# A macaron block on one core: preparation and four dense stages written as one block of straight code, in pairs of tiles

## The chip, the core and the metric

The kernel runs on one core of one Trainium2 chip. The metric is the time of one execution in microseconds (us); lower is better. The engines are named as the profile names them: PE (TensorE matmuls), PEld (its weight loads), DVE (VectorE), ACT (ScalarE), POOL (GpSimd) and SP (SyncE, which here only issues transfers).

## The reference, cut to what is computed

x has 2 x 1024 tokens of 512 numbers. Six residual layers follow each other, each on a layer-normalised copy of x:

```python
x = x + 0.5 * lora_ffn(norm(x))      # base @ W.T + b, plus 8 experts of rank 16, the best two of 8 weighted by softmax
x = x + sparse(norm(x))              # W masked by 32 x 32 blocks, plus bias
x = x + 0.5 * lora_ffn(norm(x))      # the same weights as the first
x = x + 0.5 * bin_ffn(norm(x))       # w = wscale * sign(W) + wbias, no bias
x = x + attention(norm(x))           # 32 heads of 16, rotary, causal
x = x + 0.5 * bin_ffn(norm(x))       # the same weights as the fourth
```

All matrix products keep nearly full precision: each factor is split into a rounded part (hi) and its rest (lo), and three products of parts are summed.

## The kernel before, in words

The program is a row of blocks; every engine reaches the end of one before any starts the next. `prepare_weights` loads the weights, splits and transposes three of them (`LORA_FFN`, `SPARSE`, `BIN_FFN`), the expert matrices and the block mask. `dense_stages(BEFORE)` runs four dense layers. `project_qkv`, `attention` and a second `dense_stages` (output projection and the last `BIN_FFN`, tag `end`) follow. x stays in SBUF all the time as 16 tiles of 128 tokens.

In `dense_stages` a tile T (counted through the stages) takes these steps. DVE: `bn_stats` and `bn_aggr` (L492, L497). POOL: variance plus eps, to the power -1/2 (L456, L457). DVE: normalise to `xn` (L505). PE: four transposes into one of two `xt_bank` (L346). ACT: rounded copy `xt_hi`, in a LORA stage also the unrounded `xt_sum` (L415, L414). DVE: `xt_lo` (L509). PE: twelve matmuls into one of two `y_bank` (L371 to L373). DVE: add to x (L547). POOL adds the stage's bias to x ahead of that (L466), if the stage has one: LORA and SPARSE do, BIN doesn't.

A LORA tile has a second chain: PE `experts_down` (L355), DVE copies the eight logits, takes the best two and their places (L520, L562, L569, L526), ACT one exponential (L430), DVE the two gates and their spread over the experts (L528 to L533) and `hw` (L535); PE transposes it (L363), ACT and DVE split it (L425, L514), and PE adds the experts' part with three matmuls (L380 to L382).

The order on every engine is written by hand, one tile a turn, and `over_tiles` runs the middle ten tiles of a stage as a hardware loop. In one turn PE does `experts_down` of T, the transpose of `hw` of T-1, the transposes of tile T+2, the matmuls of T, the experts' part of T-1. Side work: the twelve splits of the attention weights (`side_chunks`, L439 on ACT and L474 on POOL) are done two a tile in the first two and last four tiles of the SPARSE stage. The queue of SP carries the big loads, ACT's the small ones; SP holds x back until the expert matrices have landed:

```python
            sp.wait_ge(s_lora, 96)
            ...
                sp.dma_start(g.x[:, t:t + 4, :], x[:, t:t + 4, :]).then_inc(g.x_loaded[t // 4], 16)
```

`project_qkv` runs its two halves as a loop of two rounds; since both rounds have the same code, the second transposes four tiles more than there are.

Of the kernel before, what the change touches and what calls it, by code (L numbers as in the profile page):

```python
# [17 lines left out]
P = 128  # L18
# [15 lines left out]
LEAD = 4  # L34


class Steps:


    def __init__(self, sem):  # L40
        self.sem, self.base, self.off = sem, 0, 0

    def step(self, ins):
        self.off += 1
        ins.then_inc(self.sem, 1)

    def wait(self, eng):

        at_least(eng, self.sem, self.base + self.off)
# [5 lines left out]
    def enter(self, i, per):  # L55
        self.start = self.base + self.off
        self.per = per
        self.base, self.off = i * per + self.start, 0

    def leave(self, rounds):  # L60
        assert self.off == self.per, (self.off, self.per)
        self.base, self.off = self.start + rounds * self.per, 0


def over_tiles(eng, kinds, tile, steps=None, per=None):


    rounds = (TILES - LEAD) // 2 - 1
    for s in range(len(kinds)):
        for t in (0, 1):  # L70
            tile(s, t, s * TILES + t, t % 2)
        with eng.Fori(0, rounds) as i:
            if steps:
                steps.enter(i, per[kinds[s]])
            for p in (0, 1):
                tile(s, i * 2 + (2 + p), i * 2 + (s * TILES + 2 + p), p)
            if steps:
                steps.leave(rounds)
        for t in range(TILES - LEAD, TILES):
            tile(s, t, s * TILES + t, t % 2)  # L80


def neighbour(kinds, s, t, k):

    if not isinstance(t, int):
        return s, t + k
    n = s * TILES + t + k
    return (n // TILES, n % TILES) if 0 <= n < len(kinds) * TILES else None


def at_least(eng, sem, value):

    if not isinstance(value, int) or value > 0:
        eng.wait_ge(sem, value)


def prepare_weights(nc, ins, g):


    with ExitStack() as ctx:  # L100
        def sb(name, shape, dt=F32):
            return ctx.enter_context(nc.sbuf_tensor(name, shape, dt))

        def sem(name):
# [12 lines left out]
        wscale = sb("wscale", [P, KC])
        wbias = sb("wbias", [P, KC])
        bank = [ctx.enter_context(nc.psum_tensor(f"wbank{i}", [P, D], F32)) for i in range(6)]
        mask_bank = ctx.enter_context(nc.psum_tensor("mask_bank", [P, D], F32))  # L120
        small_bank = ctx.enter_context(nc.psum_tensor("small_bank", [P, KC, P], F32))

        s_const, s_base, s_lora, s_mask, s_bin = (sem(n) for n in (
            "const_loaded", "base_loaded", "lora_loaded", "mask_loaded", "bin_loaded"))
        s_ident, s_sparse_in, s_signs = sem("squares_loaded"), sem("sparse_loaded"), sem("signs_ready")
        s_sums, s_onmap, s_sparse, s_scaled = sem("mask_sums"), sem("mask_map"), sem("sparse_ready"), sem("bin_ready")
        s_tr, s_hi, s_lo, s_small, s_small_out = (sem(n) for n in (
            "w_transposed", "w_hi", "w_lo", "lora_transposed", "lora_copied"))
        s_own = sem("prep_vector_own")
        block = ctx.enter_context(nc.Block())  # L130
        order = (LORA_FFN, SPARSE, BIN_FFN)

        @block.sync
        def _(sp):
            def chunked(name):
                return ins[name].rearrange("(c p) k -> p c k", p=P)

            sp.dma_start(g.ident[:], ins["ident"]).then_inc(s_ident, 16)
            sp.dma_start(nat[LORA_FFN], chunked("L0_ffn_W_base")).then_inc(s_base, 16)
            sp.dma_start(mask[:], chunked("L0_attn_mask")).then_inc(s_mask, 16)  # L140
            sp.dma_start(nat[SPARSE], chunked("L0_attn_weight")).then_inc(s_sparse_in, 16)
            sp.dma_start(nat[BIN_FFN], chunked("L1_ffn_weight")).then_inc(s_bin, 16)

            sp.wait_ge(s_lora, 96)
            x = ins["L0_attn_data"].rearrange("b (t p) d -> p (b t) d", p=P)
            for t in range(0, TILES, 4):
                sp.dma_start(g.x[:, t:t + 4, :], x[:, t:t + 4, :]).then_inc(g.x_loaded[t // 4], 16)

        @block.scalar
        def _(act):  # L150
            act.dma_start(same_block[:], ins["same_block"]).then_inc(s_ident, 16)
            act.dma_start(nat_a[:], ins["L0_ffn_A"].rearrange("e r k -> (e r) k")).then_inc(s_lora, 16)
            act.dma_start(nat_router[:], ins["L0_ffn_W_router"]).then_inc(s_lora, 16)
            for c in range(KC):
                act.dma_start(nat_b[:, c, :, :], ins["L0_ffn_B"][:, c * P:(c + 1) * P, :].rearrange("e o r -> o e r")).then_inc(s_lora, 16)
            act.dma_start(wscale[:], ins["L1_ffn_wscale"].rearrange("(c p) o -> p (c o)", p=P), allow_slow_non_contiguous=True).then_inc(s_bin, 16)
            act.dma_start(wbias[:], ins["L1_ffn_wbias"].rearrange("(c p) o -> p (c o)", p=P), allow_slow_non_contiguous=True).then_inc(s_bin, 16)
            act.dma_start(g.triangle_in[:], ins["triangle"]).then_inc(s_const, 16)
            act.dma_start(g.iota[:], ins["iota"].partition_broadcast(P)).then_inc(s_const, 16)
            act.dma_start(g.bias[LORA_FFN][:], ins["L0_ffn_b_base"].partition_broadcast(P)).then_inc(s_const, 16)  # L160
            act.dma_start(g.bias[SPARSE][:], ins["L0_attn_bias"].partition_broadcast(P)).then_inc(s_const, 16)

            for n, kind in enumerate(order):
                for c in range(KC):
# [87 lines left out]
def dense_stages(nc, g, kinds, tag, out=None):  # L252
# [3 lines left out]
    with ExitStack() as ctx:  # L256
# [188 lines left out]
        def _(pool):  # L445
# [930 lines left out]
```

## Time and profile before

| | us |
|---|---|
| median of 3 runs (lowest to highest) | 1199.02 (1198.98 to 1200.05) |
| the profiled execution, its own time | 1200.04 |
| the profiled execution, span of the trace | 1198.3 |
| PE busy, share of the span | 1060.7 (89%) |
| DVE busy | 835.0 (70%) |
| ACT busy | 504.2 (42%) |
| POOL busy | 263.6 (22%) |

The span runs from the first to the last instruction of the trace; the time of the execution is 1.7 us longer, for what lies around it. Busy shares are averages over stages with different limits, so the question for each stage is which wait ends last there. The name of an instruction is its line in the kernel's file, its engine, and what it writes `<-` what it reads; in brackets stands the idle time of the engine just before it and what ended it.

### The profile page before, as it was taken

The page shows a single profiled execution, that of the slowest core. Times are in us where ns is not written, and L with a number is a line of the kernel's source. Part 1 is how long each engine was busy: PE and PEld are TensorE (multiplying, and loading weights), DVE is VectorE, ACT ScalarE, POOL GpSimd, SP SyncE. Part 2 cuts the span into 40 slices and gives each one's busy share as a digit, 9 for nine tenths or more (in the row PEclk, how much of TensorE's full clock was granted, in tenths as well). Part 3 has the DMA queues.
Part 4 walks back from the last instruction along what each step waited for, and adds up shares of the span by engine and source line. Part 5 has one row for each costly group of instructions (what it writes and reads, how often), then busy time and mean ns, then how long its engine had stood idle before and what let it go on. Part 6 is the DMA issues. An engine that isn't in the chain of part 4 may idle for free. (4 is left out here: it accounts for less than half of the span.)

```text
span 1198.3 us, 19825 instructions
## 1 busy us (share of the span) xinstructions
PE 1060.7 (89%) x6878; PEld 687.8 (57%) x6878; DVE 835.0 (70%) x1504; ACT 504.2 (42%) x1090; POOL 263.6 (22%) x413
## 2 busy tenths in 40 slices
PE   1788898888988999907799999999999999998998
PEld 1677676767777878802344444444444444436887
DVE  2788888889765667647577777777777777603575
ACT  1322213222112333300456666666676666672111
POOL 1232378323213656531000000000000000000021
PEclk9899999999998999955899999999999999998999
DMA  9400000000000323354333323233344443000012
GB/s 274 157 0 0 1 1 0 1 0 1 1 5 31 104 82 88 96 105 88 54 55 46 54 42 51 48 47 46 50 55 55 55 54 55 1 1 1 0 52 90
DMA packets 46008, 58.28 MB, mean 49 GB/s; under 512 B 12136, under 2 KB 24808, under 8 KB 45936
## 3 DMA queue, kind: packets, MB, share of 16 engines
q1 hardware_dynamic: 39360, 55.27, 22.9%
q10 hardware_dynamic: 6576, 2.06, 1.1%
q8 instruction: 45, 0.74, 0.3%
q14 instruction: 27, 0.22, 0.1%
HBM read 40.13 MB, written 16.78 MB: 47 GB/s over the span
## 5 line engine op out<-in xcount | busy, mean ns | idle before, releaser
L1241 DVE TENSOR_REDUCE att_part_max<-att_ring 128x2 f32<-128x1024 f32 (+3 forms) x384 | 355.1, 956 | 121.0 <-PE att_ring L1067 74.2
L1170 ACT ACTIVATE att_probs<-att_scores 128x512 f32<-128x512 f32 (+3 forms) x768 | 330.4, 498 | 195.4 <-PE att_scores L1099 157.0
L1067 PE MATMUL att_ring<-att_k_rows,att_q_rows 96*128 96x512 bf16 (+3 forms) x768 | 212.6, 341 | 48.3 <-DVE att_ident_b L1233 30.3
L1096 PE MATMUL att_scores<-att_q_rows,att_k_rows 99*128 99x512 bf16 (+3 forms) x768 | 217.9, 330 | 6.3 <-DMA att_q_rows<-att_neg_turned 3.8
L1112 PE MATMUL att_o<-att_probs,att_v_rows 128*32 128x512 f32 (+3 forms) x1536 | 157.9, 498 | 0.9 <-ACT att_probs L1170 0.7
L1096 PEld LDWEIGHTS att_scores<-att_q_rows,att_k_rows 99*128 99x128 bf16 x768 | 74.9, 98 | 127.4 <-ACT att_probs L1170 78.3
L1067 PEld LDWEIGHTS att_ring<-att_k_rows,att_q_rows 96*128 96x128 bf16 x768 | 69.3, 100 | 128.2 <-DVE att_part_max L1241 52.0
L1070 PE MATMUL att_ring<-att_ident_b,att_triangle 128*128 128x128 bf16 x512 | 106.6, 227 | 0.0
L1202 POOL TENSOR_TENSOR att_neg_parts<-att_neg,att_one 128x32 bf16<-128x32 f32 x16 | 4.0, 251 | 465.0 <-DVE att_neg L1246 465.0
L1099 PE MATMUL att_scores<-att_ident_b,att_triangle 128*128 128x128 bf16 x512 | 102.4, 221 | 0.0
L371 PE MATMUL ffn_y_bank<-w_hi,ffn_xt_lo 128*128 128x512 f32 x192 | 80.0, 417 | 0.7 <-DVE x L547 0.4
L373 PE MATMUL ffn_y_bank<-w_hi,ffn_xt_hi 128*128 128x512 f32 x192 | 76.1, 396 | 0.0
L372 PE MATMUL ffn_y_bank<-w_lo,ffn_xt_hi 128*128 128x512 f32 x192 | 75.9, 395 | 0.0
L415 ACT CAST ffn_xt_hi<-ffn_xt_bank 128x512 fp32r<-128x512 f32 x64 | 37.7, 589 | 79.3 <-PE ffn_y_bank L373 79.3
L1112 PEld LDWEIGHTS att_o<-att_probs,att_v_rows 128*32 128x32 f32 x1536 | 33.6, 108 | 50.7 <-issue 27.1
L1070 PEld LDWEIGHTS att_ring<-att_ident_b,att_triangle 128*128 128x128 bf16 x512 | 51.9, 101 | 11.0 <-issue 0.6
L509 DVE TENSOR_TENSOR ffn_xt_lo<-ffn_xt_bank,ffn_xt_hi 128x512 fp32r<-128x512 f32 x64 | 43.9, 686 | 18.3 <-ACT ffn_xt_hi L415 18.1
L415 ACT CAST end_xt_hi<-end_xt_bank 128x512 fp32r<-128x512 f32 x32 | 18.8, 586 | 86.8 <-PE end_y_bank L373 82.2
L1099 PEld LDWEIGHTS att_scores<-att_ident_b,att_triangle 128*128 128x128 bf16 x512 | 50.6, 99 | 5.4
L456 POOL TENSOR_TENSOR ffn_var_eps<-ffn_mean_var,ffn_eps 128x1 f32<-128x1 f32 x64 | 12.6, 197 | 172.3 <-DVE ffn_mean_var L497 172.3
L505 DVE TENSOR_SCALAR ffn_xn<-x,ffn_mean_var,ffn_rstd 128x512 f32 (+1 forms) x64 | 40.0, 625 | 13.0 <-DVE ffn_top L562 6.6
L509 DVE TENSOR_TENSOR end_xt_lo<-end_xt_bank,end_xt_hi 128x512 fp32r<-128x512 f32 x32 | 22.1, 692 | 37.1 <-ACT end_xt_hi L415 37.1
(165 smaller groups left out, 1931.5 us busy)
## 6 DMA issues: line engine op xcount, KB each, us to landing
att_q_rows<-q_parts SPq DMA_DIRECT2D x96, 128.0 KB, 4.4
att_k_rows<-k_parts SPq DMA_DIRECT2D x90, 128.0 KB, 7.1
q_parts<-qkv_parts SPq DMA_DIRECT2D x48, 128.0 KB, 2.3
k_parts<-qkv_parts SPq DMA_DIRECT2D x48, 128.0 KB, 2.3
x<-in_L_attn_data SPq DMA_DIRECT2D x4, 1024.0 KB, 11.9
out<-x SPq DMA_DIRECT2D x16, 256.0 KB, 2.1
v_then_o<-in_L_ffn_W_base SPq DMA_DIRECT2D x1, 1024.0 KB, 6.3
mask_in<-in_L_attn_mask SPq DMA_DIRECT2D x1, 1024.0 KB, 9.6
```

What stands on the lines that cost most here:

```text
L371: nc.tensor.matmul(y_bank[p][:], xt_lo[p][:, c, :], g.w_hi[k][:, c, :], start=(c == 0), stop=False)
L372: nc.tensor.matmul(y_bank[p][:], xt_hi[p][:, c, :], g.w_lo[k][:, c, :], start=False, stop=False)
L373: last = nc.tensor.matmul(y_bank[p][:], xt_hi[p][:, c, :], g.w_hi[k][:, c, :], start=False, stop=(c == KC - 1 and not lora[s]))
L415: nc.scalar.copy(xt_hi[p][:], xt_bank[p][:]).then_inc(hi_ready, 1)
L509: nc.vector.tensor_tensor(xt_lo[p][:], xt_bank[p][:], xt_hi[p][:].bitcast(F32), ALU.subtract).then_inc(lo_ready, 1)
L1067: last = nc.tensor.matmul(bank[:, s, 0:w], q_rows[buf][0:ROWS, h, i * P:(i + 1) * P], k_rows[buf][0:ROWS, h, half * D:half * D + w], start ...
L1070: last = nc.tensor.matmul(bank[:, s, w - P:w], triangle[:, 0, :], ident_b[:], start=False, stop=True)
L1096: last = nc.tensor.matmul(bank[:, 0:z - a], k_rows[buf][0:ROWS + 3, h, j * P:(j + 1) * P], q_rows[buf][0:ROWS + 3, h, a:z], start=True, st ...
L1099: last = nc.tensor.matmul(bank[:, 0:P], triangle[:, 1, :], ident_b[:], start=False, stop=True)
L1112: last = nc.tensor.matmul(o_bank[32 * h:32 * h + 32, a - half * D:z - half * D], v_rows[buf][:, j, h, :], probs[t % NPROB][:, h, 0:z - a], ...
L1170: nc.scalar.activation(probs[t % NPROB][:, h, 0:z - a], scores[n % NSCORE][:, 0:z - a], ACT.Exp, scale=float(HD) ** -0.5).then_inc(exped, 1)
L1241: nc.vector.tensor_reduce(part_max[:, :, hp, i, half], bank[:, :, 0:w], AX.X, ALU.max).then_inc(ring_done, 1)
```

## The change

`prepare_weights` is gone; the four stages of `BEFORE`, their preparation and the loads are one block. There are no hardware loops in `dense_stages` and `project_qkv` any more: every tile is written out. The order is by pairs of tiles (q, with T = 2q).

- The transposes form one row of jobs: the first weight (four jobs `w`), experts' down matrix `a`, router `r`, tiles 0 and 1; then in each pair tile T+2, the pair's side jobs, tile T+3. Job j uses `xt_bank[j % 2]`, so its transposes wait until DVE has finished job j-2. Side jobs are the experts' up matrix `b` in pair 0, and two chunks of the SPARSE weight in each of pairs 3 and 4, of the BIN weight in pairs 5 and 6. The mask is summed by DVE at the end of pair 1 and applied at the end of pair 2; the signs and the scaling of BIN are in pairs 2 and 3. The splits of the attention weights are one a pair in pairs 9 to 20.
- Normalising goes from DVE to ACT: `Identity` with scale 1/sigma and bias -mean/sigma, for which POOL makes a third small value, `shift`. The output projection's tiles are transposed straight from where attention left them, without the copy (L502).
- The gates of two tiles are made at once, with 2 x 2 x 8 numbers per row in place of 2 x 8; `hw` and its transposes, split and parts likewise, 256 columns at a time.
- Three `y_bank`, three pairs of `xt_hi`/`xt_lo`, four `xn`, eight sets of statistics; the statistics run six tiles ahead (`AHEAD`), not four.
- SP issues the first weight, half of x, mask, SPARSE weight, a quarter of x, BIN weight and the last quarter with no wait between them.
- `project_qkv` leaves out the four tiles too many.

The core of the diff (the helpers that are only renumbered are left out; all these lines are added):

```diff
+    NX, NY, NN, NS = 3, 3, 4, 8
+    AHEAD = 6
+    LAST = len(kinds) * TILES
+    PAIRS = LAST // 2
...
+            first_jobs = [("w", LORA_FFN, c) for c in range(KC)] + [("a",), ("r",)]
+            side_jobs[0] = [("b",)]
+            for n, k in enumerate((SPARSE, BIN_FFN)):
+                for c in range(KC):
+                    side_jobs[3 + 2 * n + c // 2].append(("w", k, c))
+            SUMS, MASKED, SIGNED, SCALED = 1, 2, 2, (2, 3)
+            FIRST_SPLIT = 9
+            split_at = {FIRST_SPLIT + u: u for u in range(3 * KC)}
...
+            mine = [("x", 2 * q + 2)] * (2 * q + 2 < LAST) + side_jobs[q] + [("x", 2 * q + 3)] * (2 * q + 3 < LAST)
...
+                sp.dma_start(nat[LORA_FFN], chunked("L0_ffn_W_base")).then_inc(s_base, 16)
+                load_x(0)
+                load_x(1)
+                sp.dma_start(mask[:], chunked("L0_attn_mask")).then_inc(s_mask, 16)
+                sp.dma_start(nat[SPARSE], chunked("L0_attn_weight")).then_inc(s_sparse_in, 16)
+                load_x(2)
+                sp.dma_start(nat[BIN_FFN], chunked("L1_ffn_weight")).then_inc(s_bin, 16)
+                load_x(3)
...
+            def transpose(j):
+
+                what = jobs[j]
+                bank = xt_bank[j % 2]
+                at_least(pe, lo_ready, j - 1)
...
+            def project(T):
+
+                k = kind(T)
+                pe.wait_ge(lo_ready, at["x", T] + 1)
+                at_least(pe, x_done, T - NY + 1)
...
+            for q in range(PAIRS):
+                T = 2 * q
+                if is_lora(T):
+                    experts_down(T)
+                    experts_down(T + 1)
+                later = pair_jobs[q]
+                if is_lora(T - 1) and not is_lora(T):
+                    transpose(later[0])
+                    later = later[1:]
+                if is_lora(T - 1):
+                    experts_up(T - 2)
+                    experts_up(T - 1)
+                if len(later) == len(pair_jobs[q]):
+                    for j in later[:1]:
+                        transpose(j)
+                    later = later[1:]
+                project(T)
+                for j in later:
+                    transpose(j)
+                project(T + 1)
+                if is_lora(T):
+                    transpose_hw(q)
+                if ins is not None and q == SUMS:
+                    pe.wait_ge(s_sums, KC)
+                    pe.wait_ge(x_done, T)
+                    nc.tensor.matmul(y_bank[(T + 2) % NY][:, 0:NBLK], same_block[:], block_sum[:], start=True, stop=True).then_inc(s_onmap, 1)
...
+            def normalise(T):
...
+                nc.scalar.activation(xn[T % NN][:], g.x[:, T % TILES, :], ACT.Identity,
+                                     bias=shift[T % NS][:], scale=rstd[T % NS][:]).then_inc(xn_ready, 1)
...
+                    at_least(act, multiplied, T - NX + 1)
...
+                for c in range(KC):
+                    act.dma_start(nat_b[:, c, :, :], ins["L0_ffn_B"][:, c * P:(c + 1) * P, :].rearrange("e o r -> o e r")).then_inc(s_b, 16)
+                act.dma_start(g.bias[SPARSE][:], ins["L0_attn_bias"].partition_broadcast(P)).then_inc(s_late, 16)
+                act.dma_start(wscale[:], ins["L1_ffn_wscale"].rearrange("(c p) o -> p (c o)", p=P), allow_slow_non_contiguous=True).then_inc(s_late, 16)
+                act.dma_start(wbias[:], ins["L1_ffn_wbias"].rearrange("(c p) o -> p (c o)", p=P), allow_slow_non_contiguous=True).then_inc(s_late, 16)
+                act.dma_start(g.triangle_in[:], ins["triangle"]).then_inc(s_late, 16)
+            for j in range(len(first_jobs)):
+                round_job(j)
+            for T in range(2):
+                normalise(T)
+            for T in range(2):
+                round_job(at["x", T])
+            for T in range(2, 4):
+                normalise(T)
+            for q in range(PAIRS):
+                T = 2 * q
+                if is_lora(T - 1):
+                    round_hw(q - 1)
+                if is_lora(T):
+                    ratios(q)
+                for n, j in enumerate(pair_jobs[q]):
+                    round_job(j)
+                    if n == 0:
+                        normalise(T + 4)
+                normalise(T + 5)
...
+                own.then_wait(pool, nc.gpsimd.tensor_scalar(var_eps[r][:], mean_var[r][:, 1:2], EPS, None, ALU.add))
+                own.then_wait(pool, nc.gpsimd.tensor_tensor(rstd[r][:], var_eps[r][:], neg_half[:], ALU.pow))
+                nc.gpsimd.tensor_scalar(shift[r][:], mean_var[r][:, 0:1], rstd[r][:], -1.0, ALU.mult, ALU.mult).then_inc(rstd_ready, 1)
...
+                inverse_deviation(T + AHEAD)
+                add_bias(T)
+                inverse_deviation(T + AHEAD + 1)
+                add_bias(T + 1)
...
+                own.then_wait(dve, nc.vector.tensor_copy(top_atf[:], top_at[p][:, :, 0:2]))
+                own.step(nc.vector.tensor_tensor(chosen[:], g.iota[:].rearrange("p (i k e) -> p i k e", i=2, k=2),
+                                                 top_atf[:].unsqueeze(3).broadcast_to((P, 2, 2, E)), ALU.is_equal))
...
+                own.then_wait(dve, nc.vector.tensor_scalar(total[:], ratio[p][:], 1.0, None, ALU.add))
+                own.then_wait(dve, nc.vector.reciprocal(gate[:, :, 0], total[:]))
+                own.then_wait(dve, nc.vector.tensor_tensor(gate[:, :, 1], gate[:, :, 0], ratio[p][:], ALU.mult))
+                own.then_wait(dve, nc.vector.tensor_tensor(weight[:], chosen[:], gate[:].unsqueeze(3).broadcast_to((P, 2, 2, E)), ALU.mult))
+                own.then_wait(dve, nc.vector.tensor_tensor(share[:], weight[:, :, 0, :], weight[:, :, 1, :], ALU.add))
+                at_least(dve, hwt_ready, n - 1)
+                nc.vector.scalar_tensor_tensor(hw[p][:], ra_bank[p][:, :, E:E + ER].rearrange("p i (e r) -> p i e r", e=E), LORA_SCALE,
+                                               share[:].unsqueeze(3).broadcast_to((P, 2, E, RANK)),
                                                ALU.mult, ALU.mult).then_inc(hw_ready, 1)
...
+                dve.wait_ge(hw_ready, n + 1)
...
+            for q in range(PAIRS):
+                T = 2 * q
+                if is_lora(T - 1):
+                    rest_of_hw(q - 1)
+                elif T:
+                    add_to_x(T - 1)
+                later = pair_jobs[q]
+                if is_lora(T):
+                    statistics(T + AHEAD, 2)
+                    best_two(q)
+                    gates(q)
+                    if is_lora(T - 1):
+                        add_to_x(T - 2)
+                        add_to_x(T - 1)
+                    for j in later[:1]:
+                        finish_job(j)
+                else:
+                    for j in later[:1]:
+                        finish_job(j)
+                    if is_lora(T - 1):
+                        add_to_x(T - 2)
+                        add_to_x(T - 1)
+                    statistics(T + AHEAD, 2)
+                    add_to_x(T)
+                for j in later[1:]:
+                    finish_job(j)
+                if ins is not None and q == SUMS:
+                    block_sums()
+                if ins is not None and q == MASKED:
+                    apply_mask()
...
+                    if N + SUPER < TILES:
+                        round_x(N + SUPER, n + SUPER)
```

## Rows read from the trace of the kernel before

**Rows 1.** Stretches: PE, PEld, DVE, ACT, POOL busy, PE clock, DMA share, GB/s.

```profile
0.00:49.65 49.65, 17.73 (x82) 16.04 (x83) 21.41 (x35) 12.10 (x21) 6.99 (x18) 0.93 0.75 235
49.65:57.10 7.45, 7.24 (x39) 6.08 (x39) 6.80 (x26) 1.93 (x5) 2.39 (x5) 1.00 0.43 162
57.10:142.70 85.60, 74.32 (x393) 61.05 (x393) 77.69 (x252) 22.39 (x55) 27.75 (x43) 1.00 0.00 0
142.70:214.20 71.50, 65.82 (x314) 52.07 (x313) 58.05 (x120) 19.69 (x37) 53.39 (x68) 0.98 0.00 1
214.20:300.10 85.90, 73.38 (x393) 60.80 (x392) 76.49 (x250) 22.40 (x55) 26.11 (x42) 1.00 0.00 0
300.10:355.44 55.34, 53.50 (x257) 42.70 (x255) 37.92 (x76) 9.06 (x16) 10.58 (x26) 1.00 0.00 0
209.78:213.20 3.42, 3.42 (x10) 2.66 (x10) 3.21 (x15) 0.29 (x1) 1.15 (x4) 0.54 0.02 5
```

**Rows 2.** Instructions in order of time, one LORA tile, PE.

```profile
84.23 0.33 PE L363 MATMUL ffn_hw_bank<-identity,ffn_hw 128*128 128x128 f32 x1 [0.85 <-DVE ffn_hw L535]
84.42 0.63 PE L346 MATMUL ffn_xt_bank<-identity,ffn_xn 128*128 128x128 f32 x4
84.92 0.47 PE L371 MATMUL ffn_y_bank<-w_hi,ffn_xt_lo 128*128 128x512 f32 x1
...
87.76 0.40 PE L380 MATMUL ffn_y_bank<-up_hi,ffn_hwt_lo 128*128 128x512 f32 x1
...
88.45 1.09 PE L355 MATMUL ffn_ra_bank<-router_and_down,ffn_xt_sum 128*128 128x136 f32 x8
```

**Rows 3.** The same tile's gates on DVE, and POOL beside them.

```profile
87.51 0.16 DVE L497 BATCH_NORM_AGGREGATE ffn_mean_var<-ffn_stats 128x2 f32<-128x6 f32 x1
...
87.83 0.19 POOL L456 TENSOR_TENSOR ffn_var_eps<-ffn_mean_var,ffn_eps 128x1 f32<-128x1 f32 x1 [4.21 <-DVE ffn_mean_var L497]
88.10 0.55 POOL L457 TENSOR_TENSOR ffn_rstd<-ffn_var_eps,ffn_neg_half 128x1 f32<-128x1 f32 x1
...
88.61 1.30 DVE L532 TENSOR_SCALAR ffn_share<-expert_numbers,ffn_top_atf,ffn_gate 128x8 f32<-128x8 f32 x1
88.62 1.27 POOL L466 TENSOR_TENSOR x<-x,bias_ffn 128x512 f32 x1
```

**Rows 4.** Instructions in order of time, just after the SPARSE stage.

```profile
205.30 2.66 POOL L474 TENSOR_TENSOR w_lo_v<-v_then_o,w_hi_v 128x512 fp32r<-128x512 f32 x2
...
205.81 0.96 DVE L526 CAST ffn_top_atf<-ffn_top_at 128x2 f32<-128x2 uint32 x1
...
209.09 0.33 PE L363 MATMUL ffn_hw_bank<-identity,ffn_hw 128*128 128x128 f32 x1 [3.43 <-DVE ffn_hw L535]
```

**Rows 5.** Groups by line and shape: busy us, mean ns of one, idle before.

```profile
L509 DVE TENSOR_TENSOR ffn_xt_lo<-ffn_xt_bank,ffn_xt_hi 128x512 fp32r<-128x512 f32 x64 | 43.9, 686 | 18.3 <-ACT ffn_xt_hi L415 18.1
L415 ACT CAST ffn_xt_hi<-ffn_xt_bank 128x512 fp32r<-128x512 f32 x64 | 37.7, 589 | 79.3 <-PE ffn_y_bank L373 79.3
L492 DVE BATCH_NORM_STATS2 ffn_stats<-x 128x6 f32 x40 | 27.6, 689 | 4.0 <-DVE ffn_logits L520 4.0
...
L547 DVE SCALAR_TENSOR_TENSOR x<-ffn_y_bank,x 128x512 f32 x40 | 26.9, 672 | 0.0
...
L729 PE MATMUL qkv_xt_bank<-identity,qkv_xn 128*128 128x128 f32 x80 | 14.1, 306 | 7.1 <-DVE qkv_xn L810 7.1
```

**Rows 6.** The head: ACT's and SP's queues, ACT's and PE's first work.

```profile
2.35 12.69 ACTq L155 DMA_DIRECT2D nat_b<-in_L_ffn_B  x4
...
19.96 1.28 ACT L167 ACT_TABLE_LOAD   x1 [19.96 <-issue]
...
49.65 0.48 PE L371 MATMUL ffn_y_bank<-w_hi,ffn_xt_lo 128*128 128x512 f32 x1
```

**Rows 7.** Transfers from 10 to 14 us: packets of SP's queue (q1), of ACT's (q10).

```profile
q1 hardware_dynamic: 687, 1.37, 96.6%
q10 hardware_dynamic: 687, 0.04, 14.3%
```

More of the change, by code:

```diff
@@ L53, in then_wait @@
         self.wait(eng)
[L55 to L80, printed above, removed]
@@ new lines, in is_lora, with is_normed, lora_before, normed_before @@
+        def is_lora(T):
+            return 0 <= T < LAST and kind(T) == LORA_FFN
+        def is_normed(T):
+            return T < LAST and kind(T) != OUT_PROJ
+        def lora_before(T):
+            return sum(1 for k in range(T) if is_lora(k))
+        def normed_before(T):
+            return sum(1 for k in range(T) if is_normed(k))
+        def biased_before(T):
+            return sum(1 for k in range(T) if kind(k) in g.bias)
+        has_lora = LORA_FFN in kinds
+        stats = [sb(f"stats{p}", [P, 6]) for p in range(4)]
@@ L296, in dense_stages @@
+            chosen = sb("chosen", [P, 2, 2, E])
+            weight = sb("weight", [P, 2, 2, E])
+            share = sb("share", [P, 2, E])
+            logits = [sb(f"logits{p}", [P, 2, E]) for p in range(2)]
+            hw = [sb(f"hw{p}", [P, 2, E, RANK]) for p in range(2)]
+            hwt_hi = [sb(f"hwt_hi{p}", [P, 2, P], F32R) for p in range(2)]
+            hwt_lo = [sb(f"hwt_lo{p}", [P, 2, P], F32R) for p in range(2)]
         mv_ready, rstd_ready, xn_ready, xt_ready, hi_ready, lo_ready = (sem(n) for n in (
@@ new lines, in _ @@
+            for j in range(len(first_jobs)):
[17 more added lines that the diff above has]
+                normalise(T + 5)
+                if ins is not None and q == SIGNED:
+                    act.wait_ge(s_bin, 16)
+                    for c in range(KC):
+                        nc.scalar.activation(signs[:, c, :], nat[BIN_FFN][:, c, :], ACT.Sign).then_inc(s_signs, 1)
+                if q in split_at:
+                    u = split_at[q]
@@ L482, in _, with statistics @@
             own = Steps(own_vector)
-            def statistics(s, t, T, p):
-                if normed[s]:
-                    if s:
+            def statistics(first, count):
+                Ts = [T for T in range(first, first + count) if is_normed(T)]
+                for T in Ts:
+                    if T >= TILES:
                         dve.wait_ge(x_done, T - TILES + 1)
-                    elif out is None and isinstance(t, int):
-                        for quarter in {0: (0,), LEAD: (1,), LEAD + 1: (2, 3)}.get(t, ()):
-                            dve.wait_ge(g.x_loaded[quarter], 16)
-                    own.step(nc.vector.bn_stats(stats[p][:], g.x[:, t, :]))
@@ L539, in add_to_x @@
-            def add_to_x(s, t, T, p):
-                if lora[s]:
-                    dve.wait_ge(y_ready, T + experts_before(s) + 1)
+                    elif ins is not None and T % 4 == 0:
+                        dve.wait_ge(g.x_loaded[T // 4], 16)
+                    at_least(dve, mv_ready, normed_before(T) - 3)
+                    own.step(nc.vector.bn_stats(stats[T % 4][:], g.x[:, T % TILES, :]))
+                if Ts:
+                    own.wait(dve)
+                for T in Ts:
+                    at_least(dve, rstd_ready, normed_before(T) - NS + 1)
+                    nc.vector.bn_aggr(mean_var[T % NS][:], stats[T % 4][:]).then_inc(mv_ready, 1)
@@ L1329, in program @@
         attention(nc, g)
[L1330 removed]
+        dense_stages(nc, g, (OUT_PROJ, BIN_FFN), "end", out=out)
 def rotation_tables():
```

694 lines of the change are left out of this document (302 added, 392 removed).

## The prediction, made before the change was built or run

> **What bounds the kernel now.** I read the stretches first, cut at the steps of the work: start to the first tile's matmuls, tiles 0 and 1, the rest of the first LORA stage, the SPARSE stage with two LORA tiles behind it, the rest of the second LORA stage, the BIN stage [rows 1]. Two things stand out. Nothing of the 49.65 us ahead of the first tile overlaps the stages. And PE is busy all but 1.8 of 55.3 us in the BIN stretch, but lacks 11.3 of 85.6 and 12.5 of 85.9 in the LORA ones: the change can win there and in the head, hardly in BIN. The timeline of one LORA tile names the wait: PE idles 0.85 us until DVE's `hw` [rows 2]. On DVE the last step of the gates, L532, takes 1.30 us; it began at 88.61, POOL's bias add ran from 88.62 to 89.89 [rows 3]. So the tile is a chain through DVE, stretched by POOL; a LORA tile costs 85.60/14 = 6.11 us.
>
> **PE's floor for a LORA pair.** By the starts in [rows 2]: three matmuls of 512 columns in 0.69 us, so 24 in 5.52; experts' part 2 x 0.69; `experts_down` 2 x 1.09; four transposes 0.5, twice; `hw`'s two, 0.3. Sum 10.4 us against 12.2.
>
> **Does DVE's chain still decide?** Normalising leaves DVE for ACT, where 512 columns take about 0.6 [rows 5]; ACT's pair is six evictions at 0.59 or less, two normalisings and two exponentials, some 5 us of PE's 10.4, so it is hidden; uncovered it would be 1.2 a pair. DVE's pair: statistics 2 x (0.69 + 0.17), adds 2 x 0.67, rests 2 x 0.69, twelve small steps at 0.2 (L497's 0.16 and a wait), `hw` and its rest at 0.4 each (half a tile's work, between nothing and 0.69) [rows 3, 5]: 7.6 us, below PE. But the order matters. Count from the start of `hw`'s transposes: split and rest until 1.3, statistics until 2.8, then logits, best two and places until about 4.0. POOL starts its add 0.95 after `bn_aggr` ended [rows 3]; `shift` adds 0.19 to 0.55 (L456, L457), I take 0.27 with its wait. So the first bias add runs from 4.0 to 5.2, in the middle of the gates, the second from 6.3 to 7.6. The first stalls DVE by 0.7 to 1.1; `hw` is done at 6.5 to 7.0, the add of tile T-2 at 7.2 to 7.7. PE needs that add (third `y_bank`) at 0.3 + 2.18 + 1.38 + 0.5 + 2.76 + 0.5 = 7.6. A pair then takes 10.4 to 10.6: I take 10.5.
>
> Which steps can be stalled? In the trace a cast of two numbers took 0.96 beside POOL's split of a weight [rows 4], and L532 waited out a whole add [rows 3]; I count every step of the gates that reads SBUF alone as exposed, and the instructions on PSUM as not. The Trainium skill (SBUF — State Buffer, Who interferes with whom) says that a DVE instruction in a two-port mode, or with two SBUF inputs beside a GpSimd instruction that reads SBUF, takes the pair of ports shared with GpSimd, and that whichever starts first holds it for its whole duration. By that rule the cast, `chosen`, the product, `weight` and `share` are exposed, as both rows say; a pair without any stall would be 10.4, which makes the sum -26.3.
>
> **The sum, part by part** (times of the changed kernel in its own span).
>
> 1. Head. ACT must issue all its loads before it computes. Before, its four `nat_b` issues held it 12.69 us, and its first work came at 19.96 + 1.28 [rows 6]. While SP's queue has work, the two queues move one packet each in turn, 687 and 687 in 4 us, so 172 per us [rows 7]. Before, x stood behind `nat_b`; now SP has eight loads of 1 MB queued from the start, at 1.37 MB in 4 us some 24 us of work, and `nat_b`'s 4096 packets (4 x 128 x 8 rows of 16 numbers) plus the 1280 behind them (one bias, `wscale`, `wbias`, triangle: 128 + 512 + 512 + 128) crawl at 172 per us. ACT starts at 21.3 at best, at about 27 at worst (when SP's queue has run dry); I take 25, nearer the worst because everything on ACT stands behind those packets. The skill (DMA: Bandwidth & Descriptors, Queues, rings and completion order) says that each engine alternates between its queue rows packet by packet; the trace agrees, 687 to 687. From ACT's start: four weight chunks through two banks (two rounds of 0.59 + 0.69 + a slow 0.7, 4.5 us), statistics of two tiles 1.6, POOL 1.3, two normalisings and the rounds of two tiles 4.2, third normalising, transposes: 13.2. First tile's matmuls at 38.2, not 49.65: **-11.4**.
> 2. Pair 0. DVE makes four more statistics (3.4 us) ahead of the first gates; only behind those it finishes tile 2, whose bank PE needs before tile 1's matmuls. PE idles 3.4 us. After 3.43 us idle it ran a stretch of 3.42 us at 0.54 granted, nearly the lower level of 1.2 GHz [rows 1, 4]: +1.6. In all 11.8 for 7.45: **+4.3**.
> 3. Pairs 1 to 7. Seven times 10.5 is 73.5. Block sums (2.3 of DVE, with PE waiting for them and DVE for PE) +1.4, the mask +0.7. In pairs 3 to 6 two weight jobs stand between tiles T+2 and T+3: the second needs the bank of T+2, which DVE empties only after both adds at about 8.7, and T+3 needs the first's; tile T+1's matmuls start at 9.7, not 7.6: +2.1 each, 8.4. Sum 84.0 for 85.6: **-1.6**.
> 4. SPARSE and pair 16. PE's floor is 6.5 a pair (24 x 0.23 and 8 transposes). But here each add to x waits for POOL's bias add, POOL adds only after the rstd of tile T+6, that needs DVE's statistics of T+6, and these stand behind the add of T-1 in DVE's queue. Round that circle: POOL 0.95 + 0.27 + 1.27 + 1.06 + 1.27 = 4.8, add 0.67, rest 0.69, two statistics 1.38, `bn_aggr` 0.16: 7.7 us a pair, so DVE and POOL bind, not PE. Seven such and a start of 5.2, then POOL 4.8, add and statistics 2.2, pair 16's gates 3.7, +1.6 for a low clock: 71.5, which wipes out what the old stage lost to splits at its end (3.43 idle and more): **0.0**.
> 5. Second LORA stage, pairs 17 to 23: 7 x 10.5 = 73.5 for 85.90: **-12.4**. The splits on POOL (1.4) fall behind its adds.
> 6. BIN has no bias, so no circle: PE's 54 for 55.34: **-1.3**.
> 7. `project_qkv`: 20 tiles are transposed [80 matmuls, rows 5], 16 needed; 4 x 0.5 = **-2.0** (0 to 4 x 0.7, the busy time of a tile, 14.1/20). The `end` block loses one copy ahead of its first transposes, **-0.5** (0 to -0.7). Attention is unchanged.
>
> Sum: **-24.9**. On the profiled execution (1200.04) that gives 1175.1; its time is 1.0 above the median of the runs, so on 1199.0 I predict **1174**.
>
> **Rivals.**
> - *Two bias adds hit.* If DVE is 0.2 us later or POOL 0.2 earlier than I count, `share` meets the second add at 6.3: `hw` at 8.2, add at 8.9, pair 11.9. Over 14 pairs +20: 1194. For it: L532 loses whole adds. Against: between POOL's adds lie 1.06 us, and DVE needs about 1.0 for what is left. The skill's rule on who holds the shared ports (above) is what would make this an all-or-nothing loss.
> - *Less waiting than counted.* The circle in SPARSE doesn't bind, since PE takes 6.5 there (-8), or weight jobs find free banks (-8), or ACT starts at 21.3 (-3.7): one or two of these give about 1162. Against: the orders in the code leave no other way.
> - *Slower: the low clock stays.* Idle stretches of 1.2 us a SPARSE pair and 2 a weight pair, and a head of scattered matmuls, might keep the granted clock at 1.2 GHz, as after the 3.43 idle. At that level a SPARSE pair takes 12.9 in place of 7.7, +5.2; from five such pairs on the gain of 25 is gone, eight give 1216. Against: with 0.85 idle in each LORA tile the clock was 1.00, and after the 3.43 idle the low stretch ended at 213.2 [rows 1, 2].
> - *No net change*: the gains are eaten by a mixture of these; nothing in the profile singles that out.
>
> **How the numbers follow.** Forecast 0.56 (own range 1166 to 1183: head 3.7 either way, pairs 10.4 to 10.9), two adds 0.17, less waiting 0.16, low clock 0.06, no change 0.03, smaller slips between it and the forecast 0.02. The range from 1158 to 1196 holds the first three but for their edges. Faster by over 0.2% (about what a measurement can tell) 0.91, within it 0.03, slower 0.06.
>
> **What would show it.** Right: ACT's first cast at 24 to 26 us; first tile's matmuls near 38; in LORA pairs one of `chosen` to `share` at 0.7 to 1.2 us and PE's idle there below 0.3; SPARSE pairs of 7.7 with PE at 85% and adds waiting for POOL; pairs 3 to 6 near 12.6. Wrong: `share` at 1.2 us with pairs near 12, SPARSE pairs at 6.5, a low clock in any whole stage, or an ACT that starts before 22.

## The result and the profile after

The changed kernel takes **1171.33 us** (median of 4 runs, 1171.02 to 1172.44) where the kernel before took 1199.53 in the same runs: a ratio of 0.9766, 95% interval 0.9749 to 0.9783. Forecast were 1174 and a range of 1158 to 1196. The profiled execution took 1171.07 us, its span is 1169.3 (before 1200.04 and 1198.3), so the span fell by 29.0.

The windows view of the kernel after, cut at the steps that the prediction used. The columns are those of [rows 1]; the clock stands ahead of the DMA share.

```profile
core 0: us, PE busy (x) PEld busy (x) DVE busy (x) ACT busy (x) POOL busy (x), PEclk, DMA share, GB/s
0.00:45.69 45.69, 11.18 (x53) 9.62 (x53) 9.17 (x21) 8.66 (x13) 4.62 (x18) 1.00 0.67 213
45.69:53.58 7.89, 6.77 (x36) 5.36 (x35) 5.49 (x22) 4.41 (x9) 6.82 (x14) 1.00 0.01 2
53.58:134.10 80.52, 75.06 (x427) 62.82 (x426) 63.48 (x185) 36.55 (x73) 38.57 (x62) 1.00 0.11 40
134.10:202.86 68.76, 63.11 (x313) 50.39 (x311) 35.86 (x76) 26.43 (x43) 46.24 (x73) 1.00 0.00 1
202.86:205.98 3.12, 0.00 (x2) 0.01 (x1) 2.85 (x13) 3.12 (x8) 2.85 (x5) 0.90 0.00 0
205.98:209.37 3.39, 3.39 (x18) 3.39 (x19) 3.07 (x7) 1.51 (x3) 2.77 (x4) 0.58 0.02 5
209.37:276.93 67.56, 67.56 (x378) 57.22 (x377) 51.72 (x164) 31.67 (x64) 37.85 (x60) 1.00 0.00 1
276.93:330.43 53.50, 53.01 (x257) 42.76 (x255) 29.08 (x52) 17.15 (x27) 10.54 (x30) 1.00 0.00 1
```

Set against [rows 1] and the forecast's terms (us):

| stretch | before | forecast | measured | change forecast | change measured |
|---|---|---|---|---|---|
| head, to the first tile's matmuls | 49.65 | 38.2 | 45.69 | -11.4 | -4.0 |
| pair 0 | 7.45 | 11.8 | 7.89 | +4.3 | +0.4 |
| pairs 1 to 7 (LORA) | 85.60 | 84.0 | 80.52 | -1.6 | -5.1 |
| SPARSE and pair 16 | 71.50 | 71.5 | 71.88 | 0.0 | +0.4 |
| pairs 17 to 23 (LORA) | 85.90 | 73.5 | 70.95 | -12.4 | -15.0 |
| BIN | 55.34 | 54.0 | 53.50 | -1.3 | -1.8 |
| all behind it | 842.86 | 840.4 | 838.87 | -2.5 | -4.0 |

So the total was hit partly because errors cancelled: the head gave back 7.4 us less than forecast, pair 0 and the two LORA stages 9.9 more. The second LORA stage is where the change shows cleanly: from 209.37 on PE is busy 67.56 of 67.56 us. In [rows 1] it lacked 12.5 of 85.9.

One plain LORA pair of the kernel after (no weight job, sums or mask in it), from one transpose of `hw` to the next as a window of its own, and then some of its rows in the timeline:

```profile
237.18:247.12 9.94, 9.94 (x57) 8.46 (x56) 7.65 (x24) 4.93 (x10) 5.98 (x10) 1.00 0.01 2
```

```profile
241.12 0.17 DVE L539 RECIPROCAL ffn_gate<-ffn_total 128x2 f32<-128x2 f32 x1
241.18 1.29 POOL L445 TENSOR_TENSOR x<-x,bias_ffn 128x512 f32<-128x512 f32 x1
241.32 1.17 DVE L540 TENSOR_TENSOR ffn_gate<-ffn_gate,ffn_ratio 128x2 f32<-128x2 f32 x1
...
242.53 0.19 DVE L541 TENSOR_TENSOR ffn_weight<-ffn_chosen,ffn_gate 128x32 f32<-128x32 f32 x1
...
243.42 1.29 DVE L558 SCALAR_TENSOR_TENSOR x<-ffn_y_bank,x 128x512 f32<-128x512 f32 x2
243.78 1.29 POOL L445 TENSOR_TENSOR x<-x,bias_ffn 128x512 f32<-128x512 f32 x1
...
244.26 0.47 PE L268 MATMUL ffn_y_bank<-w_hi,ffn_xt_lo 128*128 128x512 f32 x1
```

As forecast, one step of the gates waits out POOL's first bias add: L540 takes 1.17 us for 2 columns, begins 0.14 behind the start of the add and ends 0.02 behind its end; the second add meets DVE in its own adds, which read PSUM, and holds nothing. The first of those adds is ready near 244.1 (half of the 1.29 from 243.42) and PE begins the matmuls that need it at 244.26: some 0.2 us to spare, so PE sets the pair with 9.94.

### The profile page after: what moved, and what is told of

It reads as the page before. It is cut to its first block and busy times, and to the rows that moved or that the text cites. A ratio compares the mean times of both kernels' runs of the same rounds, so it can differ in the third digit from the quotient of the medians.

```text
span 1169.3 us, 18102 instructions
## 1 busy us (share of the span) xinstructions
PE 1044.9 (89%) x6862; PEld 678.3 (58%) x6862; DVE 736.8 (63%) x1231; ACT 555.1 (47%) x1151; POOL 286.6 (25%) x480
## 5 line engine op out<-in xcount | busy, mean ns | idle before, releaser
L270 PE MATMUL ffn_y_bank<-w_hi,ffn_xt_hi 128*128 128x512 f32 x192 | 75.8, 395 | 0.0
L269 PE MATMUL ffn_y_bank<-w_lo,ffn_xt_hi 128*128 128x512 f32 x192 | 75.8, 395 | 0.0
L558 DVE SCALAR_TENSOR_TENSOR x<-ffn_y_bank,x 128x512 f32<-128x512 f32 x64 | 42.9, 689 | 50.5 <-POOL x L445 31.4
L337 ACT ACTIVATE ffn_xn<-x,ffn_shift,ffn_rstd 128x512 f32<-128x512 f32 x64 | 52.5, 821 | 6.8 <-POOL ffn_shift L433 6.8
L503 DVE TENSOR_TENSOR ffn_xt_lo<-ffn_xt_bank,ffn_xt_hi 128x512 fp32r<-128x512 f32 x64 | 43.7, 686 | 14.3 <-ACT ffn_xt_hi L352 14.2
L431 POOL TENSOR_SCALAR ffn_var_eps<-ffn_mean_var 128x1 f32<-128x1 f32 x64 | 14.7, 229 | 138.4 <-DVE ffn_mean_var L487 135.5
```

Of the source, the lines that this page charges most:

```text
L269: nc.tensor.matmul(y_bank[T % NY][:], hi, g.w_lo[k][:, c, :], start=False, stop=False)
L270: last = nc.tensor.matmul(y_bank[T % NY][:], hi, g.w_hi[k][:, c, :], start=False, stop=(c == KC - 1 and k != LORA_FFN))
L337: nc.scalar.activation(xn[T % NN][:], g.x[:, T % TILES, :], ACT.Identity, bias=shift[T % NS][:], scale=rstd[T % NS][:]).then_inc(xn_ready, 1)
```

## Experiments

Each kernel is the changed one with one edit unless it says otherwise; times are medians beside 1171.33.

**The head: who holds it?** The timeline of ACT in the kernel after (ACTq rows are DMA issues), and the two queues from 24 to 28 us (packets, MB, time of the packets as a share of 16 DMA engines):

```profile
3.87 15.84 ACTq L380 DMA_DIRECT2D nat_b<-in_L_ffn_B  x4
19.74 6.64 ACTq L381 DMA_DIRECT2D bias_sparse<-in_L_attn_bias  x1
26.41 0.46 ACTq L382 DMA_DIRECT2D ffn_wscale<-in_L_ffn_wscale  x1
26.90 1.54 ACTq L383 DMA_DIRECT2D ffn_wbias<-in_L_ffn_wbias  x1
28.47 1.54 ACTq L384 DMA_DIRECT2D triangle_in<-in_triangle  x1
30.04 1.28 ACT L355 ACT_TABLE_LOAD   x1 [30.04 <-issue]
31.34 1.07 ACT L355 CAST w_hi<-ffn_xt_bank 128x512 fp32r<-128x512 f32 x2
```

```profile
q1 hardware_dynamic: 691, 1.38, 96.2%
q10 hardware_dynamic: 692, 0.04, 14.2%
```

The mechanism is the forecast's, packet against packet with SP's queue (q1), but SP's queue was still busy at 28, so ACT's first cast came at 31.3 and not at 25. Two runs took the issues off ACT.

```diff
@@ ACT
-                act.dma_start(g.bias[SPARSE][:], ins["L0_attn_bias"].partition_broadcast(P)).then_inc(s_late, 16)
...
-                act.dma_start(g.triangle_in[:], ins["triangle"]).then_inc(s_late, 16)
@@ SP, behind load_x(3)
+                sp.dma_start(g.bias[SPARSE][:], ins["L0_attn_bias"].partition_broadcast(P)).then_inc(s_late, 16)
...
+                sp.dma_start(g.triangle_in[:], ins["triangle"]).then_inc(s_late, 16)
```

> The changed kernel, but the four late loads (sparse bias, wscale, wbias, triangle) are issued on SP's queue behind its eight. Theory: the head is set by ACT, which can't compute before its last DMA issue is out (30.0 us; the fourth issue of nat_b ended at 19.7). Then the table load comes at about 19.8, the first cast at 21, the first tile's matmuls at 35.4 instead of 45.7, the stages behind keep their lengths, and the time is about 1161. Rival: the head is set by when the weights and x arrive, or by its own chain on PE and DVE: the first tile's matmuls stay near 45 and the time at 1171.

Measured: 1162.92 us; table load at 19.72, first tile's matmuls at 35.01. The stages behind kept their lengths within 0.3 us but for pair 17, which took 12.67 instead of 11.31: the low clock at its start lasted longer here, after an idle time of 3.10 on PE that was no longer than the 3.12 of the kernel after.

The second run moves nat_b as well, on SP behind `load_x(1)`.

> As the run with the four late loads on SP, and nat_b's four issues too, between the second and the third load of SP. Theory (ACT is held by its own issues): ACT is free at about 4, the base weight lands at about 6.6, the first cast comes at about 10, the first tile's matmuls at about 24, time about 1150. Rival (a load sets the head then): x lands at 12 or nat_b after 25, PE waits for it, the first tile's matmuls at 30 or more, time 1156 or more. Second rival (nothing in the head hangs on ACT): 1171.

Measured: 1149.93 us, first tile's matmuls at 24.27. ACT and PE at the start of this run:

```profile
3.96 1.28 ACT L361 ACT_TABLE_LOAD   x1 [3.96 <-issue]
10.53 0.58 ACT L361 CAST w_hi<-ffn_xt_bank 128x512 fp32r<-128x512 f32 x1 [5.29 <-PE ffn_xt_bank L228]
...
9.38 1.97 PE L228 MATMUL ffn_xt_bank<-identity,v_then_o 128*128 128x128 f32 x8 [9.38 <-DMA ffn_same_block_sb<-in_same_block]
```

Now ACT waits for PE, and PE for one of ACT's early small loads; ACT no longer waits for itself. The two steps, 10.7 and another 10.7 us, are what ACT's issues held: the head began late because of ACT's own queue, not because of x. The chain from ACT's first cast to the first tile's matmuls stayed nearly as long: 14.35 us in the kernel after, 14.00 and 13.74 in the two runs.

**The SPARSE stage: the circle through POOL.** Rows of pair 13 in the kernel after:

```profile
178.89 0.25 DVE L487 BATCH_NORM_AGGREGATE ffn_mean_var<-ffn_stats 128x2 f32<-128x6 f32 x2
...
179.16 0.23 POOL L431 TENSOR_SCALAR ffn_var_eps<-ffn_mean_var 128x1 f32<-128x1 f32 x1 [1.62 <-DVE ffn_mean_var L487]
...
180.37 1.30 POOL L445 TENSOR_TENSOR x<-x,bias_sparse 128x512 f32<-128x512 f32 x1
181.77 0.69 DVE L558 SCALAR_TENSOR_TENSOR x<-ffn_y_bank,x 128x512 f32<-128x512 f32 x1 [2.63 <-POOL x L445]
...
182.97 1.28 POOL L445 TENSOR_TENSOR x<-x,bias_sparse 128x512 f32<-128x512 f32 x1
...
184.35 0.69 DVE L558 SCALAR_TENSOR_TENSOR x<-ffn_y_bank,x 128x512 f32<-128x512 f32 x1 [1.29 <-POOL x L445]
```

POOL waits for DVE, then both adds of DVE wait for POOL: the forecast's circle, 7.98 us a pair. But pairs 8 to 11 start 6.5 us apart; only from pair 12 on is it 7.98.

```diff
-                inverse_deviation(T + AHEAD)
-                add_bias(T)
-                inverse_deviation(T + AHEAD + 1)
-                add_bias(T + 1)
+                if kind(T) == SPARSE:
+                    add_bias(T)
+                    add_bias(T + 1)
+                    inverse_deviation(T + AHEAD)
+                    inverse_deviation(T + AHEAD + 1)
+                else:
...
```

> In the SPARSE stage alone POOL adds the biases of both tiles before the two inverse deviations of tiles T+6 and T+7, not after each. Theory (a circle POOL to DVE to POOL sets the later SPARSE pairs, once the lead of six tiles is used up): pairs 12 to 15 fall from 7.97 to about 6.5 us, PE's 3.12 idle at the end of pair 16 goes and with it the low clock behind it (1.4), together -9 to -11, time about 1161. Rival (POOL's whole work in a pair, splits included, is the limit): pairs 12 to 15 stay above 7.5, at most -2, time 1169 or more.

Measured: 1160.19 us. SPARSE and pair 16 take 62.35 instead of 71.88 with PE busy 61.87 of it at a clock of 1.00, and pair 17 takes 9.95 instead of 11.31. The window of SPARSE and pair 16, and a later row of DVE, which shows the add with another releaser:

```profile
134.81:197.16 62.35, 61.87 (x313) 50.91 (x312) 41.40 (x88) 30.39 (x51) 48.65 (x79) 1.00 0.00 1
```

```profile
176.14 0.69 DVE L564 SCALAR_TENSOR_TENSOR x<-ffn_y_bank,x 128x512 f32<-128x512 f32 x1 [1.48 <-PE ffn_y_bank L270]
```

**The weight pairs.** Pairs 4 to 6, with two weight jobs each, take 12.07, 2.13 over the plain pair; 2.1 was forecast.

```diff
-                    side_jobs[3 + 2 * n + c // 2].append(("w", k, c))
+                    side_jobs[3 + 5 * n + c // 2].append(("w", k, c))
-            FIRST_SPLIT = 9
+            FIRST_SPLIT = 13
```

> The four jobs of BIN's weights move from pairs 5 and 6 (LORA) to pairs 8 and 9 (SPARSE); the splits for the projections start at pair 13 instead of 9. Theory (in a LORA pair a weight job waits for a bank that DVE empties only after its adds): pairs 5 and 6 fall from 12.06 to 9.94, and pairs 8 and 9 grow by what PE needs for two transposed chunks, 0.7 to 1.0 each, some of it hidden because POOL and DVE set the end of the SPARSE stage anyhow; -2.4 to -4.2, time 1167 to 1169. Rival (weight jobs cost the same wherever they stand, by PE's and DVE's own work): pairs 8 and 9 grow by 2.1 each, time 1171.

Measured: 1174.94 us, slower, against both expectations. Pairs 5 and 6 fell to 9.95, but SPARSE and pair 16 grew from 71.88 to 81.34. The rows of pair 8 show why:

```profile
137.82 0.69 DVE L558 SCALAR_TENSOR_TENSOR x<-ffn_y_bank,x 128x512 f32<-128x512 f32 x1 [2.60 <-POOL x L445]
138.43 1.28 DVE L506 TENSOR_TENSOR w_lo_bin<-ffn_xt_bank,w_hi_bin 128x512 fp32r<-128x512 f32 x2
139.16 0.66 PE L241 MATMUL ffn_xt_bank<-identity,ffn_xn 128*128 128x128 f32 x4 [2.48 <-DVE w_lo_bin L506]
```

The rest of the weight stands behind an add of DVE that waits for POOL: the weight job fell into the circle. With POOL's order of the run before added, this can be tested.

> BIN's weight jobs in pairs 8 and 9 and POOL's bias adds ahead of the inverse deviations in the SPARSE stage. Theory (in the run with the weight jobs moved alone, they waited behind an add of DVE that waited for POOL, 2.6 us in each of the two pairs): now a weight pair costs what it costs in LORA, 2.1 over the plain pair, so nothing is won or lost by moving it: 1160 to 1161, as with the bias adds alone. Rival (a weight pair costs 5 in SPARSE whatever POOL does): 1166.

Measured: 1161.45 us; pairs 8 and 9 cost 66.49 - 62.35 = 4.14 together, 2.07 each. So a pair with two weight jobs costs 2.1 in either stage once POOL is out of the way.

**Was the normalising the gain?** It goes back to DVE:

```diff
@@ DVE, behind finish_job of x(T+2) and of x(T+3); ACT no longer does it
+                nc.vector.tensor_scalar(xn[T % NN][:], g.x[:, T % TILES, :], mean_var[T % NS][:, 0:1], rstd[T % NS][:],
+                                        ALU.subtract, ALU.mult).then_inc(xn_ready, 1)
```

> The changed kernel with the normalising back on DVE (subtract the mean, times rstd), behind the rests of tiles T+2 and T+3. Theory (PE sets a LORA pair with 9.94 us, and DVE idles some 1.6 us a pair between its last rest and the rest of hw): the two normalisings of 0.63 fit into that idle time, LORA pairs stay at 9.9 to 10.4, the time is 1171 to 1179. Rival (the gain of the LORA stages came from taking the normalising off DVE): the pairs grow by at least 1.26 us, 14 of them by 18, time 1189 or more.

Measured: 1182.97 us, between the two. Plain LORA pairs from pair 18 on stay at 9.94 to 10.10, which is the theory's; the loss is elsewhere: pair 0 and pairs 1 to 7 take 95.0 instead of 88.4 (pair 3, with weights and mask, 14.55 instead of 12.80), SPARSE and pair 16 75.8 instead of 71.9, pair 17 12.36 instead of 11.31. Part of it may be POOL again: between 149 and 210 us eight normalisings took 1.53 to 1.57 us instead of 0.54, each begun some 0.02 us behind a bias add. How much of the loss that makes was not tested.

**Were the gates of two tiles at once the gain?**

```diff
@@ best_two and gates: every step from logits to hw
-                own.then_wait(dve, nc.vector.tensor_tensor(share[:], weight[:, :, 0, :], weight[:, :, 1, :], ALU.add))
+                for i in range(2):
+                    ...
+                    own.then_wait(dve, nc.vector.tensor_tensor(share[:, i, :], weight[:, i, 0, :], weight[:, i, 1, :], ALU.add))
```

> The changed kernel with the steps of the gates made for one tile after the other, in the same places (from the copy of the logits to hw, fifteen instructions instead of eight). Theory (the adds of DVE are ready only 0.2 us before PE needs them, so what lengthens the gates lengthens the pair): DVE needs about 1.6 us more between the statistics and the adds, a LORA pair takes about 11.3, 14 pairs +20, time about 1190. Rival (PE has room for it): the pairs stay at 9.94 and the time at 1171 to 1173.

Measured: 1228.99 us, 1.0246 times the kernel before (1.0229 to 1.0263): the side was right, the size three times what I expected, a plain pair 13.85 instead of 11.3. Rows of one pair of this run in the timeline, then two windows of the same pair:

```profile
270.28 1.15 DVE L532 TENSOR_TENSOR ffn_chosen<-expert_numbers,ffn_top_atf 128x16 f32<-128x16 f32 x1
...
273.05 0.93 DVE L544 TENSOR_TENSOR ffn_gate<-ffn_gate,ffn_ratio 128x1 f32<-128x1 f32 x1
...
275.59 0.48 PE L268 MATMUL ffn_y_bank<-w_hi,ffn_xt_lo 128*128 128x512 f32 x1 [2.13 <-DVE x L565]
```

```profile
272.86:275.59 2.73, 0.60 (x6) 0.39 (x4) 2.56 (x7) 2.09 (x4) 1.10 (x1) 1.00 0.00 0
275.59:280.02 4.43, 4.43 (x13) 3.41 (x14) 1.65 (x3) 0.20 (x1) 1.29 (x1) 0.61 0.00 0
```

Both bias adds now hold a step of the gates, PE idles 2.13 us, and then runs its next tile at a granted clock of 0.61, near the lower level of 1.2 GHz: 4.43 us for work that takes 2.86 in the kernel after. Two runs shorten POOL's add to one column; they leave out the bias of the other columns.

```diff
+                    w = 1 if kind(T) == LORA_FFN else D
-                    nc.gpsimd.tensor_tensor(g.x[:, t, :], g.x[:, t, :], g.bias[kind(T)][:], ALU.add).then_inc(bias_in, 1)
+                    nc.gpsimd.tensor_tensor(g.x[:, t, 0:w], g.x[:, t, 0:w], g.bias[kind(T)][:, 0:w], ALU.add).then_inc(bias_in, 1)
```

> The kernel with the gates of one tile after the other, with POOL's bias add of the LORA stages cut to the first column of x (the bias of the other columns is left out). Theory (of the 3.91 that single gates cost a pair, 2.0 are two bias adds that each hold a step, which makes PE idle long enough for the low clock, 1.6): without the holds the adds are ready 1.3 - 1.0 later than in the changed kernel, PE idles 0.3 to 0.6, the clock stays at 1.00, and a plain LORA pair takes 10.2 to 10.6; time 1175 to 1182. Rival (the cost is the seven more instructions and their waits): a pair of 12 or more, time above 1205.

Measured (single gates, short add): 1182.52 us. A pair takes 10.55, PE idles 0.38 and the clock is 1.00:

```profile
237.09:247.64 10.55, 10.17 (x57) 8.47 (x56) 7.89 (x33) 4.93 (x10) 3.73 (x10) 1.00 0.00 1
```

So of the 3.9 us that single gates cost a pair, 0.6 are what is left of the longer chain without any hold; 3.3 are the two held steps and the low clock behind them (4.43 - 2.86 = 1.6 of it).

> In the LORA stages POOL adds the bias to the first column of x alone, so that its instruction is short; the bias of the other columns is left out. Theory (the first bias add holds one step of the gates for 1.0 us, but PE is the limit there): that step falls from 1.18 to about 0.16, plain LORA pairs stay at 9.94, pairs 3 to 6, where PE waits for DVE's rest behind the adds, fall by about 1.0 each, pair 16 by 1; -4 to -5, time about 1166. Rival (the held step is on the path in every pair): all pairs fall by 1.0, -15, time about 1156.

Measured (paired gates, short add): 1169.25 us, above both, and nearer the theory. The held step falls to 0.16, plain pairs stay at 9.92: the hold is covered. My expectation for the weight pairs failed: they fell to 11.97 only. Rows of pair 5 in this run:

```profile
105.95 0.68 DVE L504 TENSOR_TENSOR ffn_xt_lo<-ffn_xt_bank,ffn_xt_hi 128x512 fp32r<-128x512 f32 x1
106.19 1.15 PE L222 MATMUL ffn_xt_bank<-identity,v_then_o 128*128 128x128 f32 x8
107.45 1.29 DVE L507 TENSOR_TENSOR w_lo_bin<-ffn_xt_bank,w_hi_bin 128x512 fp32r<-128x512 f32 x2 [0.81 <-ACT w_hi_bin L355]
108.19 0.66 PE L241 MATMUL ffn_xt_bank<-identity,ffn_xn 128*128 128x128 f32 x4 [0.85 <-DVE w_lo_bin L507]
```

The bank of tile T+2 is free in time, the second weight job waits for nothing, and the pair is hardly shorter: tile T+3 waits for the first weight job's own way through its bank (transposes, ACT's cast, DVE's rest). That wait would be gone if only one job stood between two x jobs and DVE emptied their bank early, as it does in SPARSE.

**Versions that beat both kernels.** The slow loads on SP together with the bias adds first:

> The changed kernel with the two edits that helped: all slow small loads on SP's queue, and in the SPARSE stage POOL's two bias adds ahead of the inverse deviations. Theory: the two sit in different stages and add up, 1149.9 - 11.1 = about 1139, the first tile's matmuls at 24.3 and SPARSE with pair 16 in 62.4. Rival: with the head shorter, x or the sparse weight or wscale comes too late for its pair and PE waits for a load: 1142 or more.

Measured: 1138.38 us, ratio to the kernel before 0.9492 (0.9479 to 0.9505). The two add up: the first tile's matmuls start at 23.99, SPARSE and pair 16 take 62.34, and the gains of 21.4 and 11.1 us give 33.0 together.

To that, BIN's weight jobs one a pair:

```diff
+                    side_jobs[3 + c // 2 if n == 0 else 9 + c].append(("w", k, c))
+            FIRST_SPLIT = 15
@@ PE ahead of project(T), and DVE's first finish_job
+                    first = 1 + (kind(T) == SPARSE) * len(side_jobs[q])
```

> The kernel with the slow loads on SP and the bias adds first, and BIN's four weight jobs one a pair in pairs 9 to 12 (SPARSE), each put ahead of the matmuls of tile T; the splits start at pair 15. Theory (the price of a weight pair is the round trip of the first job through its bank, 1.4 of the 2.1, not the transposes, 0.35 each): pairs 5 and 6 fall to 9.94 (-4.2), pairs 9 to 12 grow by 0.35 each (+1.4), together -2.8, time 1135 to 1136. Rival (a job costs half of 2.1 on PE and DVE, however it is placed): 1138 to 1139.

Measured: 1135.48 us, ratio 0.9467 (0.9454 to 0.9479). Pairs 5 and 6 take 9.93, SPARSE and pair 16 64.09, 1.75 more for four jobs:

```profile
108.95:173.04 64.09, 63.61 (x329) 52.65 (x328) 43.30 (x92) 29.09 (x49) 40.82 (x73) 1.00 0.14 50
```

With the round trip hidden, a job costs 0.44 us, little more than its transposes (0.35). One job a pair inside the LORA stage was not run. This is the fastest kernel here.

## Why the prediction was right, step by step

- *Head (-11.4, measured -4.0): right mechanism, wrong size.* The step that failed is "at about 27 at worst (when SP's queue has run dry)". I took SP's 8 MB at the rate of [rows 7] from the start; in the first 12 us of the span that queue moved only 2.46 MB, while ACT's queue moved 0.70, and it ran dry between 29 and 30; ACT's last two issues took 1.54 each, to 30.0. So ACT's first cast was 6.3 late (31.3 for 25); from there to the matmuls it took 14.3, not 13.2. The Trainium skill (DMA: Bandwidth & Descriptors, Queues, rings and completion order) says that a DMA engine takes its queue rows in turn packet by packet, and the 691 to 692 agree with it. The two runs on SP show what it costs: ACT stands still until its last issue is out.
- *Pair 0 (+4.3, measured +0.4): wrong order in time.* I put the four statistics behind the matmuls of tile 0. In the trace tiles 4 and 5 had theirs at 44.0, ahead of those matmuls, while PE was still in `experts_down`, and tiles 6 and 7 from 45.5 on; PE idled 1.12 and not 3.4, and no low clock followed.
- *LORA pairs (10.5, measured 9.94): floor 0.46 too high.* For `experts_down` I added busy times, whose modelled ends overlap: eight matmuls 1.09 by [rows 2], so 2.18 a pair; from start to start sixteen take 1.77. Four transposes take 0.35 and 0.39 where [rows 2] have 0.50. The twelve matmuls of a tile make up part of it, with 2.88 and 2.86 for 2.76. That DVE's chain ends just in time held: adds at 7.2 to 7.7 were forecast, the first is ready 6.9 after the start of the pair, and single gates cost at once (in the two runs with the short add they put DVE's adds 1.6 later).
- *The held step: right.* One step at 1.17, so 1.0 of stall, where 0.7 to 1.1 was forecast; with the add cut to one column 0.16. The step began behind the add, and this agrees with the rule of the Trainium skill (SBUF — State Buffer, Who interferes with whom), by which whoever starts first holds the shared ports for its whole duration. (In [rows 3] the two begin within 0.01 us, so who was first can't be read there.) The rival "two bias adds hit" did not happen, and by the run with single gates its 1.4 a pair was too little: there two held steps and the low clock cost 3.3.
- *Weight pairs (+2.1): right number, half the reason.* The wait for T+2's bank is there, but without it the first job's round trip waits nearly as long (2.13 and 2.05 over the plain pair). Block sums and mask cost 1.7 and 0.7, 1.4 and 0.7 were forecast.
- *SPARSE and pair 16 (71.5, measured 71.88): a number hit by luck.* The circle was forecast with 7.7 for every pair; it turns in 7.98, but not before the lead of six tiles is used up, four pairs later. Pairs of 6.5 were on the list of what would show the forecast wrong, and four of the eight were that short. From pair 8's matmuls to pair 15's it took 49.9 us where seven circles make 53.9. At the end PE idled 3.12, and the low clock came, but in pair 17 (0.58 for 3.39 us, work that takes 2.0), so its 1.6 is not in this stretch. What made up for both is the start and the end: 22.0 us, where 5.2 + 4.8 + 2.2 + 3.7 = 15.9 were forecast.
- *Normalising on ACT: hidden, as said,* though one took 0.82 and not 0.6. It gives plain LORA pairs nothing. Without the gates of two tiles at once they would have lost: 13.85, where pairs 17 to 22 of the kernel before start 12.70 to 12.78 apart. What the order by pairs and the third bank gave by themselves was not tested.
- *Behind BIN:* the projections fell by 1.8 (forecast 2.0), the wait ahead of the `end` block from 1.99 to 1.51 as forecast. Attention took 1.5 less with unchanged code: 545.7 for 547.2. In the eleven experiments it lay between 545.1 and 547.3, so a difference of this size is what executions have among themselves; its reason stays open, and the change is not credited with it.

## What to carry to other kernels

An engine that issues loads ahead of its first computation starts no earlier than its last issue is out, and here four issues of small packets alone held it 15.84 us: put small-packet loads on a queue whose engine computes nothing. Ask of each chain that ends "just in time" what a second hit costs, because an idle stretch of PE is paid twice when the clock falls behind it. A circle between queues binds only when the lead is used up, so price the lead, and make PE's floor from starts, not from busy times.

## What the runs showed of the hardware

In the head after, 16 matmuls of `experts_down` took 3.28 us (42.05 to the next matmul at 45.33, no idle time recorded in it), in a stage 1.77, while the column of the granted clock reads 1.00 there: in the head that column did not tell PE's speed. PE's idle of 1.55 ahead of a weight job (pair 3) left the clock at 1.00 in the stretch behind it, 2.13 in the run with single gates and 3.12 at the end of pair 16 were followed by 0.61 and 0.58. How long the low clock lasts differed: behind an idle of 3.12 and of 3.10 pair 17 took 11.31 and 12.67.
